# Twenty-three groups of rows fetched row by row from SyncE and ScalarE instead of gathered by GpSimd

### What is the reference?

```python
edge_index = jnp.stack([src, dst])
x = _layernorm(x + _L0_gnn_ref(x, edge_index, ...))        # attention: messages by src, summed by dst
x = _layernorm(x + _L1_gnn_ref(x, W_self, W_neigh, src, dst))
    # h_sparse = top 32 of each row of x @ W_neigh; segment_sum(h_sparse[src], dst) / degree
x = _layernorm(x + _L2_gnn_ref(x, Wf, Wb, ..., src, dst, etypes))
    # proj = x @ W[r] for 16 relations; segment_sum(proj[etypes, src], dst), and the same backward (dst, src)
x = _layernorm(x + _L3_gnn_ref(x, edge_index, ...))        # two transformer layers:
    # q of the edge's row, k and v gathered by the other end, exp of clipped scores, segment sums
return x
```

### What does the change do?

In e1 and e2b, every 24th group, and in e3a and e3b every 46th (8, 7, 4 and 4 groups), is left out of GpSimd's loop. VectorE writes the byte offset of each of its 512 rows into an SBUF tile (`offsets`); a queue copies the offsets of 64 partitions to one partition (`words`), loads 16 of them at a time into registers, and issues one DMA of 1,024 bytes a row into a buffer of its own, `extra`, which holds one group. In e1 and e2b, SyncE and ScalarE take 256 rows each; in e3a and e3b SyncE takes all 512. The next single group's rows are issued once the last one's have been used. The users of a single group read `extra` and wait for the semaphores of those DMAs. The last two of the 832 tiles, which are always empty, are not gathered in any stage. SyncE and ScalarE wait for what the tables need before their first row. The diff is cut to what moves; a helper that waits for the stores of e2b's table, and a flag of e0 that is merged with another, are left out.

```diff
@@ -120,6 +121,7 @@
         max0 = sb("max0", [P, R * G * HEADS])
         moments = sb("moments", [P, NB * 11])
         cols = sb("cols", [P, 8])
+        offsets = sb("offsets", [P, (8 + 7 + 4) * 4], i32)
         ps = ctx.enter_context(nc.psum_tensor("ps", [P, 8, 512], f32))
 
         recs_d = dram("recs_d", [OFF + P * TP, KD])
@@ -177,6 +179,13 @@
         oneT = msg[:, R * G * W3:R * G * (W3 + P)].rearrange("p (r g w) -> p r g w", r=R, g=G)
         qk3 = big1[:, 0:R * G * D].rearrange("p (r g w) -> p r g w", r=R, g=G)
         rows4 = rows[:, :, :].rearrange("p (r g) w -> p r g w", g=G)
+        SINGLE = {"e1": list(range(24, NG - 1, 24)), "e2b": list(range(54, NG - 1, 24)),
+                  "e3a": list(range(46, NG - 1, 46)), "e3b": list(range(46, NG - 1, 46))}
+        FETCHERS = {"e1": ("sp", "act"), "e2b": ("sp", "act"), "e3a": ("sp",), "e3b": ("sp",)}
+        OFFSETS = {"e1": 0, "e2b": 8 * G, "e3a": 15 * G, "e3b": 15 * G}
+        HALF = P // 2
+        extra = xts[:, :, :].rearrange("p a b -> p (a b)")[:, 0:G * 264].rearrange("p (g w) -> p g w", g=G)
+        words = {"sp": xs[0:1, 3:5, :].bitcast(i32), "act": xs[HALF:HALF + 1, 3:5, :].bitcast(i32)}
         emb = big2[:, 0:NB * D]
         q_sb = big2[:, NB * D:2 * NB * D]
         tab1 = acc[:, 0:5 * 512]
@@ -235,17 +244,81 @@
         def of(s, name):
             return name + "_again" if s == AGAIN else name
 
+        def is_single(s, n):
+            return n in SINGLE.get(s, [])
+
+        def tiles_in(n):
+
+            return min(G, FILLED - n * G)
+
         def gathered(s, n, h):
 
-            return 16 * G * (NG // R) * turn[s] + (16 * G // R) * (n - h) + 16 * G
+            earlier = sum(tiles_in(m) for x in STAGES[:turn[s]] for m in range(h, NG, R) if not is_single(x, m))
+            return 16 * (earlier + sum(tiles_in(m) for m in range(h, n + 1, R) if not is_single(s, m)))
+
+        def after_rows(eng, s, n, h):
+
+            if is_single(s, n):
+                j = SINGLE[s].index(n)
+                for who in FETCHERS[s]:
+                    after(eng, f"extra_{s}_{who}{j % 2}", 16 * P * G // len(FETCHERS[s]) * (j // 2 + 1))
+            else:
+                after(eng, of(s, f"rows_ready{h}"), gathered(s, n, h))
+
+        def rows_of(s, n, h):
+            return extra if is_single(s, n) else rows4[:, h, :, :]
+
+        def make_offsets(s, slots, per, word):
+
+            for j, n in enumerate(SINGLE[s]):
+                at = OFFSETS[s] + j * G
+                nc.vector.tensor_scalar(offsets[:, at:at + G],
+                                        slots[:, n * G * per:(n + 1) * G * per].rearrange("p (g w) -> p g w", w=per)[:, :, word],
+                                        10, None, ALU.logical_shift_left).then_inc(sem("offsets"), 1)
+
+        WORDS_AT_ONCE = 16
+
+        def fetch_single(eng, kind, who, s, table):
+
+            lanes = [0, HALF] if len(FETCHERS[s]) == 1 else [HALF * FETCHERS[s].index(who)]
+            chunks = [(j, first) for j in range(len(SINGLE[s])) for first in lanes]
+            flat = table.rearrange("n c -> (n c)").bitcast(u8).rearrange("(o n) -> o n", o=1)
+            before = ["e1", "e2b", "e3a"][:["e1", "e2b", "e3a", "e3b"].index(s) + 1]
+            after(eng, "offsets", sum(len(SINGLE[x]) for x in before))
+            loaded = sum(len(SINGLE[x]) * (2 // len(FETCHERS[x])) for x in STAGES[:turn[s]] if x in SINGLE and who in FETCHERS[x])
+
+            def words_load(c):
+                j, first = chunks[c]
+                at = OFFSETS[s] + j * G
+                eng.dma_start(words[who][:, c % 2, :], offsets[first:first + HALF, at:at + G]).then_inc(sem(f"words_{who}"), 16)
+            words_load(0)
+            for c, (j, first) in enumerate(chunks):
+                after(eng, f"words_{who}", 16 * (loaded + c + 1))
+                if c + 1 < len(chunks):
+                    words_load(c + 1)
+                if j > 0 and first == lanes[0]:
+                    if s in ATTENTIONS:
+                        after(eng, "att_res", NG * ATTENTIONS.index(s) + SINGLE[s][j - 1] + 1)
+                    else:
+                        after(eng, "group_sum", summed(s, SINGLE[s][j - 1]))
+                for a in range(0, HALF * G, WORDS_AT_ONCE):
+                    _, at = nc.values_load_multi_w_load_instructions(
+                        words[who][:, c % 2, a:a + WORDS_AT_ONCE], engines=(kind,), min_val=0, max_val=(table.shape[0] - 1) * 1024,
+                        skip_runtime_bounds_check_because="the place of a row, made of the number that the gathers take")
+                    for i in range(WORDS_AT_ONCE):
+                        p, k = first + (a + i) // G, (a + i) % G
+                        eng.dma_start(extra[p:p + 1, k, 0:C].bitcast(u8), flat[:, bass.ds(at[i], 1024)])\
+                            .then_inc(sem(f"extra_{s}_{who}{j % 2}"), 16)
 
         def gather_loop(pool, s, table, width, slots, words, word, free):
 
             for n in range(NG):
                 h = n % R
+                if is_single(s, n):
+                    continue
                 free(n, h)
                 pool.nop(nofuse=True)
-                for k in range(G):
+                for k in range(tiles_in(n)):
                     j = h * G + k
                     at = (n * G + k) * words + word
                     nc.gpsimd.indirect_dma_start(
@@ -337,8 +410,8 @@
         def sum_pe(pe, s, width, loop=groups):
             def body(n, h):
                 after(pe, "tile_onehot", onehots0[s] + n + 1)
-                after(pe, f"rows_ready{h}", gathered(s, n, h))
-                sum_group(pe, s, n, h, width, lambda k: rows[:, h * G + k, 0:width])
+                after_rows(pe, s, n, h)
+                sum_group(pe, s, n, h, width, lambda k: rows_of(s, n, h)[:, k, 0:width])
             loop(pe, body)
 
         AHEAD = 2
@@ -1453,9 +1530,9 @@
                 older = not isinstance(n, int) or n > 1
                 add = adder(dve, s, block_s, n - 2, W3, lambda k: one_before(n - 2, k)) if older else lambda k: None
                 after(dve, "att_q", start + n + 1)
-                after(dve, f"rows_ready{h}", gathered(s, n, h))
+                after_rows(dve, s, n, h)
                 nc.vector.tensor_tensor(qk3[:, h, :, :], ps[:, 2 + h % 2, :].rearrange("p (g d) -> p g d", d=D),
-                                        rows4[:, h, :, 0:D], ALU.mult).then_inc(sem("att_qk"), 1)
+                                        rows_of(s, n, h)[:, :, 0:D], ALU.mult).then_inc(sem("att_qk"), 1)
                 add(0)
                 dve.wait_ge(sem("att_qk"), start + n + 1)
                 nc.vector.tensor_reduce(att[:, 0, :], qk3[:, h, :, :].rearrange("p g (a d) -> p (g a) d", d=HD),
@@ -1477,7 +1554,7 @@
                 after(dve, "att_p", start + n + 1)
                 nc.vector.tensor_tensor(
                     res3[:, h, :, 0:D].rearrange("p g (a d) -> p g a d", d=HD),
-                    rows4[:, h, :, D:2 * D].rearrange("p g (a d) -> p g a d", d=HD),
+                    rows_of(s, n, h)[:, :, D:2 * D].rearrange("p g (a d) -> p g a d", d=HD),
                     bc(res3[:, h, :, D:W3].unsqueeze(3), [P, G, H3, HD]), ALU.mult).then_inc(sem("att_res"), 1)
             one_hot(dve, s, slots_s, KS, 0, 0)
             one_hot(dve, s, slots_s, KS, 1, 1)
@@ -1561,6 +1638,9 @@
 
                 w_load(0, 0)
                 w_load(1, 1)
+                for h in range(2):
+                    sp.wait_ge(sem(f"top_stored{h}"), TOP_STORED[h])
+                fetch_single(sp, mybir.EngineType.SP, "sp", "e1", table1)
 
                 def pairs(q, s, more):
                     for g in range(NB // 5):
@@ -1624,6 +1705,7 @@
                 row("w_loaded", ln1_bias, ln1_b)
                 for dst_ap, src_ap in ((WP, wp_b), (WP_POS, w_pos), (LN1_S, ln1_s), (LN1_B, ln1_b), (LN2_S, ln2_s), (LN2_B, ln2_b)):
                     column("w_loaded", dst_ap, src_ap)
+                fetch_single(sp, mybir.EngineType.SP, "sp", "e2b", table2b)
 
                 def table_rows(s, table):
                     for c in range(NB // 5):
@@ -1632,7 +1714,11 @@
                                      big1[:, 5 * c * 2 * D:(5 * c + 5) * 2 * D].rearrange("p (j w) -> p j w", w=2 * D))\
                             .then_inc(sem("table_stored"), 16)
                 table_rows("t2", table3[0])
+                sp.wait_ge(sem("table_stored"), TABLE_STORED["t2"])
+                fetch_single(sp, mybir.EngineType.SP, "sp", "e3a", table3[0])
                 table_rows("t3", table3[1])
+                sp.wait_ge(sem("table_stored"), TABLE_STORED["t3"])
+                fetch_single(sp, mybir.EngineType.SP, "sp", "e3b", table3[1])
                 full = N // P
                 for c in range(NB // 5):
                     after(sp, tr("t5", "normed"), per_norm("t5", 5 * c + 5))
@@ -1692,8 +1778,7 @@
                 for s in range(2):
                     pool.wait_ge(sem(f"pf_stored{s}"), 32 * PAIRS * (NB // 5) // 2)
```

(25 more changed lines are left out.)

### Where does the old version spend its time?

How to read it: one execution, slowest core, us unless ns; L and a number is a source line. 1 busy time by engine, 2 the same in 40 slices (tenths; PEclk the granted TensorE clock), 3 DMA queues, 4 the chain that set the end, 5 groups by cost and what they waited for, 6 DMA issues and landing times.

```text
span 7174.4 us, 80690 instructions
## 1 busy us (share of the span) xinstructions
PE 4625.5 (64%) x17709; PEld 3295.6 (46%) x17709; DVE 4648.1 (65%) x11321; ACT 1220.6 (17%) x4097; POOL 5131.6 (72%) x5310
## 2 busy tenths in 40 slices
PE   4555555455555896777776555556666766676676
PEld 3333333333433343444444433335656655666665
DVE  7888888777785434555555444446666666666666
ACT  4666664000000100000000000003111112111113
POOL 4777773577777777777777777775777775777774
PEclk8777777777777998999999877778888887888888
DMA  4332221333333365555553333332333332333332
GB/s 105 59 59 56 54 55 38 96 106 105 106 100 99 119 160 155 158 158 157 158 158 115 106 105 106 105 106 89 104 105 104 104 103 87 104 104 104 103 104 81
DMA packets 498703, 753.27 MB, mean 105 GB/s; under 512 B 217154, under 2 KB 350520, under 8 KB 497976
## 3 DMA queue, kind: packets, MB, share of 16 engines
q0 software_dynamic: 235904, 603.99, 29.3%
q1 hardware_dynamic: 262328, 144.15, 7.5%
HBM read 622.95 MB, written 124.78 MB: 104 GB/s over the span
## 4 chain that ended last, share of the span: by engine, by line
PE 30%; issue 22%; DVE 16%; POOL 15%; DMA 7%; SPq 5%; DVEq 5%; ACT 1%; POOLq 0%; ACTq 0%
PE ps L333 19%; POOL rows L251 15%; DVE acc L310 8%; PE ps L2096 5%; PE ps L1030 5%; SPq L1536 4%; DVEq L307 3%; DMA rows<-table3b,slots_s 2%; DMA rows<-table3a,slots_s 2%; DMA rows<-table,slots_d 2%; DVE onehot L272 1%; DVEq L310 1%; DVE msg L1478 1%; SPq L1532 1%; DVE big L769 1%
## 5 line engine op out<-in xcount | busy, mean ns | idle before, releaser
L310 DVE TENSOR_TENSOR acc<-acc,ps 128x256 f32 (+3 forms) x4992 | 1887.6, 378 | 1406.9 <-PE ps L333 938.1
L333 PE MATMUL ps<-rows,onehot 128*128 128x256 f32 (+1 forms) x4992 | 1575.3, 471 | 1209.6 <-issue 592.3
L251 POOL DMA_INDIRECT rows<-table,slots_d x1664 | 1624.9, 977 | 703.0 <-issue 535.5
L333 PEld LDWEIGHTS ps<-rows,onehot 128*128 128x128 f32 x4992 | 1108.0, 233 | 1760.0 <-issue 1171.0
L333 PE MATMUL ps<-msg,onehot 128*128 128x136 f32 (+1 forms) x4992 | 1283.9, 418 | 537.5 <-DVE msg L750 237.6
L333 PEld LDWEIGHTS ps<-msg,onehot 128*128 128x128 f32 x4992 | 985.3, 254 | 826.6 <-DVE msg L750 448.4
L251 POOL DMA_INDIRECT rows<-table3b,slots_s x832 | 807.4, 970 | 269.2 <-issue 199.8
L251 POOL DMA_INDIRECT rows<-table3a,slots_s x832 | 806.5, 969 | 269.7 <-issue 196.4
L251 POOL DMA_INDIRECT rows<-table2b,slots_s x832 | 795.9, 957 | 264.6 <-issue 220.6
L251 POOL DMA_INDIRECT rows<-table2f,slots_d x832 | 790.9, 951 | 262.9 <-issue 219.9
L1457 DVE TENSOR_TENSOR big<-ps,rows 128x512 f32<-128x512 f32 x416 | 287.8, 692 | 724.0 <-DMA rows<-table3a,slots_s 361.4
(11 more groups left out here) (309 smaller groups left out, 4471.2 us busy)
## 6 DMA issues: line engine op xcount, KB each, us to landing
table2f<-big SPq DMA_DIRECT2D x80, 640.0 KB, 4.8
table2b<-msg SPq DMA_DIRECT2D x200, 256.0 KB, 2.8
rows<-table,slots_d POOLq DMA_INDIRECT x1664
slots_d<-recs_d SPq DMA_DIRECT2D x832, 2.5 KB
rows<-table2f,slots_d POOLq DMA_INDIRECT x832
rows<-table2b,slots_s POOLq DMA_INDIRECT x832
rows<-table3a,slots_s POOLq DMA_INDIRECT x832
rows<-table3b,slots_s POOLq DMA_INDIRECT x832
```

Of the source, the lines that this page charges most:

```text
L251: nc.gpsimd.indirect_dma_start(out=rows[:, j, 0:width], out_offset=None, in_=table[:, :], in_offset=bass.IndirectOffsetOnAxis(ap=slots[:, ...
L310: added = nc.vector.tensor_tensor(acc[:, bass.ds(b * width, width)], acc[:, bass.ds(b * width, width)], sum_of(s, n, k, width), ALU.add)
L333: last = nc.tensor.matmul(sum_of(s, n, k, width), onehot[:, h, k, :], rhs(k), start=True, stop=True)
```

### How fast was the old version?

| | before |
|---|---|
| time, median of 3 runs (lowest to highest) | 7170.46 us (7170.06 to 7174.14) |
| the profiled execution's own time / its span | 7176.28 us / 7174.4 us |
| GpSimd (POOL) busy | 5131.6 us, 72% |
| VectorE (DVE) busy | 4648.1 us, 65% |
| TensorE (PE) busy | 4625.5 us, 64% |
| ScalarE (ACT) busy | 1220.6 us, 17% |
| chain that ended last | PE 30%, issue 22%, DVE 16%, POOL 15%, DMA 7%, SyncE's queue 5%, DVE's queue 5% |
| software queue (gathers) | 235,904 packets, 603.99 MB, 29.3% of 16 engines' span |
| hardware queue | 262,328 packets, 144.15 MB, 7.5% |

### Did it help?

Run time went down by 0.79%.

| | before | after |
|---|---|---|
| time, median (lowest to highest) | 7172.3 us (7170.06 to 7178.16, 4 runs) | 7117.57 us (7114.27 to 7122.76, 4 runs) |
| ratio, 95% interval | | 0.9921 [0.9906, 0.9936] |
| span of the profiled execution | 7174.4 us | 7112.5 us |

A forecast was written before the change was run, and what follows sets the result against it. GpSimd's gathers were taken to bound the four stages. Savings of 116 us for 23 groups and 10 us for empty tiles, less 5, 4 and 7 us, made 110 us off: 7,060 us, range 7,025 to 7,165.

The forecast's parts named there:

- the forecast of 110 us off: Whole kernel: 116 us from 23 groups plus 10 from empty tiles, less 5, 4 and 7 us, gives 110 us off.
- GpSimd sets the pace, about 5 us a group: Four stages where groups move: GpSimd's indirect gathers set the pace, 5.04 or 5.09 us a group of four tiles.
- Rows at 0.40 us fit barely into the time they have: Row fetches on the queues: issue and register work take 0.40 us a row, against about 0.43 us available.
- two terms of the sum: Row issue: 333 ns for a DMA with a register's address, and register work of 37 and 29 ns, together 0.40 us.
- the strongest way to the other side: Row fetches: rows take 0.61 us each, as such DMAs do elsewhere, ending at about 8,270 us; chance of slower 0.21.
- More DMA traffic shouldn't slow the gathers: GpSimd's gathers beside row DMAs: no slowing, as a stage at 157 GB/s still takes 1.25 us a gather.
- Eight and seven groups at 5.0 us: The two stages with every 24th group moved: the 8 and 7 groups save about 5.0 us each.
- An allowance of 7 us: Moved groups: late rows give back some 7 us of the gain.
- Two empty tiles at the end of each stage, 10 us in six stages: End of each of six stages: two gathers fewer save at most 15 us, counted as 10 us.
- One group lost in the stretch where VectorE sorts: The first stage's stretch where VectorE sorts: one group's gain is hidden, 5 us in the sum.

### Why was the prediction half right?

The main cause of the measured outcome: the 23 groups were fetched in time (TensorE waited 4.3 us for their rows, all told), but only 8 of them gave their full 5 us. In the two stages where SyncE and ScalarE fetch at once, their single-row DMAs together overload, by all that the packets show, one of the 16 DMA engines; GpSimd's gathers, which need all 16, then land up to 8 us late (4 of a group's 64 semaphore increments come as much as 9.7 us after its last gather instead of 1.8 us), and GpSimd, having skipped a group, stalls on a full ring and gives most of the skip back: 18.2 and 25.8 us in the two stages. With those row DMAs left out the two stages took 1033.6 and 1016.5 us instead of 1053.4 and 1042.1 us: 45 us, most of the 55 us that were missing from the forecast of 110 us off. The two lengths of the changed kernel are from another chip, but on the chip of that run a kernel with the same row DMAs at half the bytes took 1053.3 and 1041.1 us.

- **GpSimd sets the pace, about 5 us a group: right.** The two stages with SyncE alone fell by 20.1 and 19.8 us for four groups each, and when one queue fetched four groups in each of the other two, these fell by 20.4 and 21.1 us. All four figures have the two empty tiles among them. In four traces on another chip the first two stages, with the same code, were up to 10 us longer; the kernel before, whose time is 10 us longer there too, was not traced there, so the size rests on few traces.
- **Rows at 0.40 us fit barely into the time they have: right, in part by luck, as two terms of the sum were off and made up for each other.** 256 rows took 104.85 us, 0.41 us each. The issue itself was 225 to 228 ns on SyncE, not 333 ns, and the load of 16 offsets into registers, 1.23 us at the median, took back much of that. The queue then stood for 20 us, so the strongest way to the other side, rows at 0.61 us and 8,270 us, did not come up.
- **"More DMA traffic shouldn't slow the gathers": this is the step that failed.** It was read from the stage that moves 157 GB/s with gathers at 1.25 us. The rate did hold: a gather took 946 ns, and with all groups gathered beside the same row DMAs 830 gathers took 1.26 us each. The time to landing did not hold: from a group's first gather to its first matmul it went from 6.6 us to 10.8 us at the median, and to 13.3 to 14.5 us in the last group ahead of a skipped one. Bytes were the wrong measure: halving them left the stages at 1053.3 and 1041.1 us. What counted was that a row's DMA is one run of bytes on one engine, at 4.9 issued a us against about 4.6 served.
- **Eight and seven groups at 5.0 us: the mis-sized term.** These 75 us came to 22.5 us with the two empty tiles of each stage among them. An allowance of 7 us had been made for late rows, for which TensorE waited 4.3 us, none for late gathers.
- **Two empty tiles at the end of each stage, 10 us in six stages:** the stage that nothing else changed got 1.5 us shorter, less than the 2.5 us that two gathers take; the first stage did not get shorter at all (1088.1 and 1089.2 us).
- **One group lost in the stretch where VectorE sorts: right.** With the row DMAs left out, groups 150 to 180 of that stage, one of them skipped, took 167.4 us against 168.7 us before.

The range, 7,025 to 7,165 us, held the time because it had been drawn wide on the side of rows that don't fit, which was not what happened. That the gathers land late, and that this is what the row DMAs cost, the runs show. That one engine is overloaded is worked out of the trace: one of the sixteen final writes of a gather is late, only while both queues fetch, and the packets of the rows follow one another without overlapping by more than 9 ns. No trace names the engine, and rows spread over several engines were not tried.

### What carries over to other kernels?

When work moves to a second path, ask not only whether that path is fast enough but what it shares with the first: here a gather is done when the slowest of 16 DMA engines is, and a stream of single-row DMAs falls on one of them. A second hardware queue doubled the issue but not the engine behind it; one queue at 2.4 rows a us delayed nothing, two at 4.9 gave back most of the gain, and with half the groups from one queue the two stages were 18 us shorter than with all of them from two queues at half the bytes, on one chip (1044.7 and 1031.8 against 1053.3 and 1041.1 us; the ratios, 0.9896 [0.9879, 0.9912] and 0.9921 [0.9906, 0.9936] for the change, just overlap). Look at the lag from a transfer's issue to its user as well as at its rate, and count what a ring of buffers still covers when one of its turns is skipped.

### What did the runs show of the hardware?

- Single-row DMAs from two queues, beside the gathers, were served at about 4.6 a us, 0.22 us each, whether they carried 1,024 or 512 bytes, though a 1,024-byte packet is mostly recorded at 46 ns. The Trainium skill, DMA: Bandwidth & Descriptors, "Issuing engines are not separate DMA queues", says that DMAs end on the same 16 engines whichever engine starts them; the trace agrees, with packets up to 8.3 us behind their issue at the end of a fetch by two queues and about 1 us with one.
- The issue of a DMA with a register's address takes 225 to 228 ns on SyncE and 214 ns on ScalarE for one row of 1,024 bytes, and as much for 512, against 333 ns for 128 runs of 20 bytes in the first stage. A load of 16 words into SyncE's registers took 1.23 us, of 4 words 0.30 us.
